# Norms split between three engines, joined products with C, and an earlier part of adj*x

### Which function is being tuned?

```python
h = relu(adj @ x @ gcn_w + gcn_b)
mu, var = h.mean(-1, keepdims=True), h.var(-1, keepdims=True)
h = (h - mu) * rsqrt(var + EPS) * ln_g + ln_b          # norm "h"
xz = h @ w_in;  xc, z = xz[:, :256], xz[:, 256:]
u = silu(causal_conv4(xc) + conv_b)
dbc = u @ w_xp                                          # dt (8), B (16), C (16)
dt = softplus(dbc[:, :8] @ w_dt + b_dt);  A = -exp(A_log)
hst = exp(dt * A) * hst + dt * B * u                    # scan over the rows, 16 states
y = (hst @ C + u * D_skip) * silu(z)
x = layernorm(x + y @ w_out)                            # norm "o"
```

### What does the change do?

GpSimd no longer does the additions and products of a norm, only the power; VectorE makes var + EPS and -mean behind the statistics, and ScalarE multiplies -mean with the power, one column of four at a time, before it applies the norm. The product with C of a GpSimd turn is one instruction over both halves (128x1024, C broadcast over the halves) that waits for both; before, each half had its own instruction and wait. The second half of chunk 2's adj*x (matmuls 48 to 95) stood in turns 9 to 12 of chunk 0; it now stands before turn 0.

```diff
@@ -1529,11 +1529,12 @@
             at[0] = 0
             hbuf, nr1 = cut(CH), cut(CH)
             wink = cut(K * DI).rearrange("p (k d) -> p k d", k=K)
-            z2_pairs = [[cut(CH) for _ in range(NH)] for _ in range(4)]
-            cwb = [z2_pairs[0][0], z2_pairs[0][1]]
-            cw_all = z2f[:, at[0] - 8 * CH:at[0] - 6 * CH].rearrange("p (d k) -> p d k", k=K)
+            wide = [cut(NH * CH) for _ in range(4)]
+            cw_all = wide[0].rearrange("p (d k) -> p d k", k=K)
             first = [xs2[:, i * CH:(i + 1) * CH] for i in range(8)]
-            w_pairs = z2_pairs + [first[2:4], first[6:8]]
+            wide += [xs2[:, i * CH:(i + NH) * CH] for i in (2, 6)]
+            wide = [w.rearrange("p (h t) -> p h t", h=NH) for w in wide]
+            w_pairs = [[w[:, h, :] for h in range(NH)] for w in wide]
             residual = first[4:6]
             osb = qf[:, 0:CH]
             h_all = qf[:, CH:2 * CH + K - 1]
@@ -1694,6 +1695,10 @@
                     nc.scalar.activation(hbuf, PB[:, :], ACT.Relu).then_inc(m["h_rdy"], 1)
                 elif step == "hn":
                     act.wait_ge(m["hrstd"], k + 1)
+                    for q in range(4):
+                        last = nc.scalar.activation(hnb[:, q:q + 1], hnb[:, q:q + 1], ACT.Identity, scale=mst[:, 1, q:q + 1])
+                    last.then_inc(m["hnb_rdy"], 1)
+                    act.wait_ge(m["hnb_rdy"], k + 1)
                     for q in range(4):
                         last = nc.scalar.activation(hbuf[:, q * P:(q + 1) * P], hbuf[:, q * P:(q + 1) * P], ACT.Identity,
                                                     scale=mst[:, 1, q:q + 1], bias=hnb[:, q:q + 1])
@@ -1781,19 +1786,18 @@
             def act_out(act, c):
                 act.wait_ge(m["orstd"], c + 1)
                 for q in range(4):
+                    last = nc.scalar.activation(onb[:, q:q + 1], onb[:, q:q + 1], ACT.Identity, scale=mst[:, 3, q:q + 1])
+                last.then_inc(m["onb_rdy"], 1)
+                act.wait_ge(m["onb_rdy"], c + 1)
+                for q in range(4):
                     last = nc.scalar.activation(osb[:, q * P:(q + 1) * P], osb[:, q * P:(q + 1) * P], ACT.Identity,
                                                 scale=mst[:, 3, q:q + 1], bias=onb[:, q:q + 1])
                 last.then_inc(m["o_rdy"], 1)
 
-            def pool_norm(pool, k, mv4, nb, i, ready, powered, done):
+            def pool_power(pool, k, i, ready, done):
 
                 pool.wait_ge(ready, k + 1)
-                nc.gpsimd.tensor_tensor(mst[:, i, :], mv4[:, :, 1], lnc[:, 0, :], ALU.add).then_inc(powered, 1)
-                nc.gpsimd.tensor_tensor(nb[:, :], mv4[:, :, 0], lnc[:, 1, :], ALU.mult).then_inc(powered, 1)
-                pool.wait_ge(powered, 3 * k + 2)
-                nc.gpsimd.tensor_tensor(mst[:, i + 1, :], mst[:, i, :], neg_half[:, 0:4], ALU.pow).then_inc(powered, 1)
-                pool.wait_ge(powered, 3 * k + 3)
-                nc.gpsimd.tensor_tensor(nb[:, :], nb[:, :], mst[:, i + 1, :], ALU.mult).then_inc(done, 1)
+                nc.gpsimd.tensor_tensor(mst[:, i + 1, :], mst[:, i, :], neg_half[:, 0:4], ALU.pow).then_inc(done, 1)
 
             def pool_dtu(pool, k):
                 o = own(k)
@@ -1822,26 +1826,24 @@
                 if t >= 2 and is_pool(t - 2):
                     s = t - 2
                     pool.wait_ge(c_in[s % BUFS], 16 * (s // BUFS + 1))
-                    for h in range(NH):
-                        pool.wait_ge(m["kept"], NH * s + h + 1)
-                        w = w_pairs[pair(s)][h]
-                        nc.gpsimd.tensor_tensor(w, w, cs_[s % BUFS], ALU.mult).then_inc(m["prod_p"], 1)
-
-            def bn_of(seq, buf, i, mv4, ready):
+                    pool.wait_ge(m["kept"], NH * s + NH)
+                    w = wide[pair(s)]
+                    nc.gpsimd.tensor_tensor(w, w, cs_[s % BUFS].unsqueeze(1).broadcast_to([P, NH, CH]), ALU.mult)\
+                        .then_inc(m["prod_p"], NH)
+
+            def bn_of(seq, buf, i, mv4, nb, row, ready):
 
                 for q in range(4):
                     seq(nc.vector.bn_stats(bn[:, i + q, :], buf[:, q * D:(q + 1) * D]))
-                    ins = nc.vector.bn_aggr(mv4[:, q, :], bn[:, i + q, :])
-                    if q < 3:
-                        seq(ins)
-                    else:
-                        ins.then_inc(ready, 1)
+                    seq(nc.vector.bn_aggr(mv4[:, q, :], bn[:, i + q, :]))
+                nc.vector.tensor_scalar(nb[:, :], mv4[:, :, 0], -1.0, None, ALU.mult)
+                nc.vector.tensor_scalar(mst[:, row, :], mv4[:, :, 1], EPS, None, ALU.add).then_inc(ready, 1)
 
             def dve_prep(dve, seq, k, step):
                 o = own(k)
                 if step == "stats":
                     dve.wait_ge(m["h_rdy"], k + 1)
-                    bn_of(seq, hbuf, 0, mvs, m["hvar"])
+                    bn_of(seq, hbuf, 0, mvs, hnb, 0, m["hvar"])
                 elif step == "a":
                     for h in range(NH):
                         dve.wait_ge(m["sp_p"], NH * k + h + 1)
@@ -1890,7 +1892,7 @@
                     dve.wait_ge(m["o_out"], 16 * c)
                 nc.vector.tensor_tensor(osb, PB[:, :], residual[c % 2], ALU.add).then_inc(m["o_read"], 1)
                 dve.wait_ge(m["o_read"], c + 1)
-                bn_of(seq, osb, 4, omv4, m["ovar"])
+                bn_of(seq, osb, 4, omv4, onb, 2, m["ovar"])
 
             out_c = out.rearrange("(c q p) d -> c p q d", q=4, p=P)
 
@@ -1973,6 +1975,7 @@
                             pe_ax(pe, 2, 12 * (i - 3), 12 * (i - 2))
                     for k, step in [s for t in range(-4, 0) for s in steps(PE_STEPS, t)]:
                         pe_prep(pe, k, step)
+                    pe_ax(pe, 2, 48, 96)
                     for t in range(TN):
                         c, n = t // S, t % S
                         for s in sums_at(t):
@@ -1982,7 +1985,7 @@
                         for k, step in steps(PE_STEPS, t):
                             pe_prep(pe, k, step)
                         for step, ahead, lo, hi in AX_PARTS:
-                            if n == step and c + ahead < NC and (c + ahead > 2 or lo >= 48):
+                            if n == step and c + ahead < NC and c + ahead > 2:
                                 pe_ax(pe, c + ahead, lo, hi)
                     for s in sums_at(TN) + sums_at(TN + 1) + sums_at(TN + 2):
                         pe_sum(pe, s)
@@ -2020,21 +2023,18 @@
 
                 @block.gpsimd
                 def _(pool):
-                    nc.gpsimd.memset(lnc[:, 0, :], EPS).then_inc(m["lnc_rdy"], 1)
-                    nc.gpsimd.memset(lnc[:, 1, :], -1.0).then_inc(m["lnc_rdy"], 1)
-                    pool.wait_ge(m["lnc_rdy"], 2)
-                    pool_norm(pool, 0, mvs, hnb, 0, m["hvar"], m["hpow"], m["hrstd"])
+                    pool_power(pool, 0, 0, m["hvar"], m["hrstd"])
                     pool_dtu(pool, 0)
                     for t in range(TN):
                         c, n = t // S, t % S
                         pool_main(pool, t)
                         if n == 0 and c + 1 < NC:
-                            pool_norm(pool, c + 1, mvs, hnb, 0, m["hvar"], m["hpow"], m["hrstd"])
+                            pool_power(pool, c + 1, 0, m["hvar"], m["hrstd"])
                         if n == 15 and c + 1 < NC:
                             pool_dtu(pool, c + 1)
                         if n == 14 and c:
-                            pool_norm(pool, c - 1, omv4, onb, 2, m["ovar"], m["opow"], m["orstd"])
-                    pool_norm(pool, NC - 1, omv4, onb, 2, m["ovar"], m["opow"], m["orstd"])
+                            pool_power(pool, c - 1, 2, m["ovar"], m["orstd"])
+                    pool_power(pool, NC - 1, 2, m["ovar"], m["orstd"])
 
                 @block.vector
                 def _(dve):
```

More of the change, by code:

```diff
@@ L1237, in build @@
                  "prod_v prod_p summed yz_rdy o_ps o_read ovar orstd o_rdy o_out osb_free A_rdy "
-                 "x_out x_back cw_in wk_rdy stage_rdy bc_out sp_p sp_a zs_rdy bias_rdy hpow opow lnc_rdy").split()
+                 "x_out x_back cw_in wk_rdy stage_rdy bc_out sp_p sp_a zs_rdy bias_rdy hnb_rdy onb_rdy").split()
         m = {n: sem("m_" + n) for n in names}
```

### What does the profiler show before the change?

The page is one execution under the profiler, slowest core; times in us unless marked ns, Lnnn a source line. Parts: engine busy times, 40 slices in busy tenths (PEclk is TensorE's granted clock), DMA queues, the critical chain, the costliest instruction groups (busy, mean ns, idle before and its releaser), DMA issues.

```text
span 1149.6 us, 14512 instructions
## 1 busy us (share of the span) xinstructions
PE 1011.1 (88%) x4814; PEld 513.8 (45%) x4814; DVE 823.0 (72%) x1408; ACT 590.8 (51%) x1206; POOL 555.0 (48%) x551
## 2 busy tenths in 40 slices
PE   4786789999989999999977899999999999887573
PEld 3454455554445555554433343544444443433231
DVE  4768998992087654443117797898989899898984
ACT  3557777881034111111155657676666767666531
POOL 0000000000021010000019899999999999999993
PEclk9676799999999999999998999999999999998887
DMA  8748888980000000000213344343444344444431
GB/s 279 248 150 291 289 294 290 312 282 1 1 1 10 1 1 1 1 1 1 92 49 100 124 124 157 124 145 118 147 150 139 132 134 142 130 145 132 147 128 47
DMA packets 65680, 145.38 MB, mean 126 GB/s; under 512 B 8889, under 2 KB 13761, under 8 KB 65473
## 3 DMA queue, kind: packets, MB, share of 16 engines
q1 hardware_dynamic: 65600, 144.41, 38.4%
HBM read 139.67 MB, written 4.72 MB: 126 GB/s over the span
## 4 chain that ended last, share of the span: by engine, by line
PE 27%; POOL 11%; issue 8%; DVE 4%; ACT 1%; DVEq 0%; POOLq 0%; ACTq 0%
PE bank L1668 12%; PE bank L906 8%; POOL z L1820 6%; PE bank L1638 3%; POOL z L1828 2%; POOL xs L1820 1%; DVE bank L1867 1%; PE bank L1653 1%; PE bank L1679 1%; PE bank L1644 1%; POOL xs L1828 1%; DVE z L1867 1%; POOL big L1804 1%; DVE z L1874 0%; POOL mst L1794 0%
## 5 line engine op out<-in xcount | busy, mean ns | idle before, releaser
L1668 PE MATMUL bank<-z,ident 128*128 128x512 f32 x368 | 185.6, 638 | 32.6 <-DVE z L1874 25.7
L1820 POOL TENSOR_TENSOR z<-big 128x512 f32<-128x512 f32 x152 | 189.6, 1282 | 0.6 <-PE bank L1668 0.2
L906 PE MATMUL bank<-big,z 128*128 128x512 fp8e4 x768 | 173.3, 379 | 1.0 <-PEq L313 1.0
L525 PE MATMUL bank<-z,big 128*128 128x388 bf16 x1024 | 169.5, 327 | 0.4 <-DVE z L818 0.4
L476 PE MATMUL bank<-big,z 128*128 128x512 fp8e4 x672 | 161.5, 386 | 0.2 <-DVE big L730 0.2
L1778 ACT ACTIVATE bank<-big,alog 128x512 f32<-128x512 f32 x224 | 145.6, 685 | 19.6 <-DVE z L1848 10.7
L580 ACT ACTIVATE z<-z 128x1024 f32<-128x1024 uint32 x128 | 134.7, 1054 | 39.4 <-DVE q_mem L659 39.1
L1867 DVE TENSOR_TENSOR_SCAN bank<-bank,state,z 128x512 f32<-128x512 f32 x94 | 116.5, 1280 | 29.3 <-POOL z L1820 11.7
L730 DVE CAST big<-bank 128x1024 fp8e4<-128x1024 bf16 x96 | 117.1, 1221 | 27.3 <-PE bank L500 26.0
L525 PEld LDWEIGHTS bank<-z,big 128*128 128x128 fp8e4 x1024 | 99.1, 97 | 70.4 <-issue 0.7
L1668 PEld LDWEIGHTS bank<-z,ident 128*128 128x128 f32 x368 | 71.8, 202 | 127.1 <-issue 59.1
(11 more groups left out here) (238 smaller groups left out, 1324.4 us busy)
## 6 DMA issues: line engine op xcount, KB each, us to landing
z<-in_adj_dram SPq DMA_DIRECT2D x128, 512.0 KB, 4.9
big<-bc_rows SPq DMA_DIRECT2D x256, 256.0 KB, 3.5
x_rows<-xs SPq DMA_DIRECT2D x1, 2048.0 KB, 9.0
xs<-x_rows SPq DMA_DIRECT2D x8, 256.0 KB, 3.8
out_dram<-q_mem SPq DMA_DIRECT2D x8, 256.0 KB, 3.2
z<-in_L_gnn_conv_w_dram SPq DMA_DIRECT2D x1, 512.0 KB, 4.4
bc_rows<-big SPq DMA_DIRECT2D x7, 64.0 KB, 3.1
win<-in_L_gnn_w_in_dram SPq DMA_DIRECT2D x1, 256.0 KB, 2.7
```

Source lines behind the costliest of these rows:

```text
L525: last = nc.tensor.matmul(row_bank(r)[:, 0:ZW], at8[:, r, jb, :], z2[:, jb, 0:ZW], start=(jb == 0), stop=(jb == T - 1))
L906: last = nc.tensor.matmul(l3_bank(k)[:, :], z1[:, jb, part * D:(part + 1) * D], at8[:, 4 * k:4 * k + 4, jb, :], start=(i == 0), stop=(i == ...
L1668: nc.tensor.matmul(Y[h][:, :], ident[:, :], w_pairs[pair(t)][h], start=first_of_chunk(t), stop=last_of_chunk(t)).then_inc(m["summed"], 1)
L1820: nc.gpsimd.tensor_tensor(w_pairs[pair(t)][h], own(c)["dtu"][h], bs[t % BUFS], ALU.mult)\
```

### How fast was the old version?

| | before |
|---|---|
| median of 3 runs | 1149.91 us (1149.82 to 1151.16) |
| the profiled execution's own time | 1151.3 us |
| its span in the profile | 1149.6 us |
| TensorE (PE) busy | 1011.1 us, 88% |
| VectorE (DVE) busy | 823.0 us, 72% |
| ScalarE (ACT) busy | 590.8 us, 51% |
| GpSimd (POOL) busy | 555.0 us, 48% |
| chain that ended last | PE 27%, POOL 11%, issue 8%, DVE 4% |

### What was predicted before the run?

GpSimd was taken to bound the end and, with TensorE, the middle chunks. Gains of 5 (last two chunks), 7 (five middle chunks) and 3 us (early adj*x), less 1, made 14 us: 1136 us, 8 in 10 between 1126 and 1146.

### What happened to the run time?

Run time went up by 1.6%.

The changed kernel takes 1166.62 us (median of 4 runs, 1166.53 to 1174.84) against 1150.2 us before in the same comparison: the ratio is 1.0158, with a 95% interval of 1.012 to 1.0195. The forecast was 1136 us, that is, faster than before. The profiled execution took 1166.53 us, with a span of 1164.2 us.

The account below looks back on a forecast made before the run.

Parts of the forecast that it names:

- VectorE gets two small operations per norm and ScalarE four, with a wait; both have room.: In each norm: VectorE and ScalarE can take over GpSimd's small operations; VectorE is 86.44 to 92.19% busy.
- GpSimd sets the pace at the end, and shares it with TensorE in the middle: From about 600 us: 2.8 us less GpSimd work per chunk saves 5 us in the last two chunks, 7 in five others.
- Joining two products: GpSimd's products with C: saves about 0.2 us each, 8 times a chunk, 1.6 us.
- The early adj*x: Chunk 0: 48 matmuls, 10.8 us, move into TensorE's 13.0 us wait before the first transposition; 3 us gained.
- The longer ScalarE part of each norm costs about 1 us, at the last norm above all.: ScalarE's extra steps in each norm: a loss of about 1 us, subtracted from the sum of gains.
- The way to the other side that was named: Joined product waits for both halves, transposition for ScalarE's steps: 0.5 us lost per chunk, 1154 us; over 0.2% slower: 0.07.

### Why was the prediction wrong?

The main cause: in the new division of the norm, VectorE's small operation with a constant, which makes -mean, is held up by GpSimd's running products. It takes 1.9 us (median over the output's norms; 2.97 and 4.16 us in the last two chunks) where the same operation takes 0.17 us beside an idle GpSimd, and VectorE's scan of the turn stands behind it. With a reduction of the same size in its place (sign and EPS left out) it took 0.157 us, and the kernel 1155.7 us in place of 1166.6. The second cause is ScalarE's four new column operations, 0.85 us in front of each norm: without them alone the kernel took 1161.6 us. Without both it took 1148.9 us, against 1151.1 before in the same comparison; with the norms as before and the rest of the change in place 1150.5 us, against 1149.8 before. So the new norms make the loss.

The Trainium skill, page "SBUF — State Buffer", section "Who interferes with whom", states that a VectorE operation with a constant can enter a mode that uses the port pair shared with GpSimd, that whoever comes second then waits, and that on this chip a reduction never contends. The traces agree: 1.9 us against 0.157 us with GpSimd running beside both.

Point by point:

- "VectorE gets two small operations per norm and ScalarE four, with a wait; both have room." This is the step that failed. It was judged by busy shares (VectorE 86 to 92% of the windows). But statistics, norm, next statistics and gate are one serial stretch that goes from VectorE to ScalarE and back (the gate is VectorE's product with silu(z) that ends a chunk), and what is put into it lengthens it whatever the shares: it went from 21.7 to 23.8 us per chunk. And the price of VectorE's operation was taken as small without a row that showed one of its form beside a busy GpSimd.
- "GpSimd sets the pace at the end, and shares it with TensorE in the middle", so that 2.8 us less GpSimd work per chunk would bring 12 us. This failed too. GpSimd lost 17.6 us in all, but with both new costs out of the norm a chunk still took 66.8 us, against 66.0 before, and GpSimd's waiting for ScalarE's copies of the scan's state rose from 5.8 to 20.3 us between 700 and 1000 us. The joined product is one part of this (next point); the other is seen with the joined product kept in both kernels: taking GpSimd's three small operations out of each norm (546.1 to 537.0 us busy) left a chunk at 66.8 us in place of 66.5; VectorE's two new operations, even as reductions, stand in the serial stretch, which took 22.0 against 21.7 us. Even in the last two chunks, where TensorE has room, 0.5 and 0.8 us came of the 2.5 us each. So, it seems, another chain is about as long as GpSimd's work was, and the busy share of 97 to 99% hid it. By GpSimd's waits it runs through VectorE's scans and ScalarE's copies of the state; in the kernel before, a wait of up to 1.4 us about once a chunk for that copy was the sign of it. How far TensorE, 97% busy in the middle chunks, takes part there was not isolated, and no run has the products separate and both new costs out of the norm, so whether the lighter norm pays there stays open.
- Joining two products was to save 0.2 us each, 1.6 us a chunk. This failed too. One joined product saves 0.15 us (2.31 us up to the next instruction, against 2.46), but of two kernels that differ in it alone, both with the norms as before and the early adj*x, the one with the joined product has middle chunks of 66.54 us, the other of 65.97 us. This 0.6 us lies between the gate and the next norm (44.8 against 44.2 us), and GpSimd's waiting for the state copies, which the joined product needs of both halves, is 13.8 us against 6.0 us between 700 and 1000 us. In the whole time the two are not apart (1150.5 and 1149.3 us). With the norms moved, undoing the joined product alone brought nothing (1168.3 us): that part of a chunk became 0.7 us shorter, but VectorE's held operation went from 1.9 to 2.5 us, and the part from the norm to the gate became 0.5 us longer.
- The early adj*x was to bring 3 us. It brought 2.8 us up to the gate of chunk 0, 1.9 us up to that of chunk 4; alone it gave a ratio of 0.9981 (0.9958 to 1.0003). TensorE's wait in front of the first transposition was filled (13.0 us fell to 3.0), and this term was about right up to there, but alone it shortened the whole kernel by 2 us at most.
- "The longer ScalarE part of each norm costs about 1 us, at the last norm above all." It was mis-sized: it costs about 0.75 us in every chunk, 5 us in all.
- The way to the other side that was named (1154 us) had its losses in the joined product's wait for both halves and in TensorE's queue, 0.5 us per chunk net. The first was real, 0.6 us in a middle chunk with the norms as before, but not the cause here: undone alone it brought nothing back. TensorE's wait for the transposition had not grown; the loss came in through VectorE, which wasn't among its steps.

### What carries over to other kernels?

An engine that is 98% busy need not set the pace alone, as another chain of about the same length can run beside it: before taking work off it, follow one period through every engine that hands it its inputs, and put nothing new into that round. An operation that moves from GpSimd to VectorE must be chosen by its form: beside a busy GpSimd, a 128x4 operation with a constant cost 1.9 us and a reduction of the same size 0.16 us. And a small operation's price is read beside the work that will run next to it, not from an idle stretch.

### What did the runs show of the hardware that was not expected?

VectorE's held operation does not get in between two GpSimd instructions that follow each other: near the end it began at 1129.44 us, during a GpSimd product that ended at 1131.13, and ended only at 1133.60, after two more GpSimd instructions that were back to back. GpSimd stopped at 1133.58 only because its next instruction, the power, needed VectorE's result. The Trainium skill, page "SBUF — State Buffer", section "Summary: rules for kernel authors", states that the second to issue is blocked until the first finishes. Taken for the one GpSimd instruction that ran, this would end the wait at 1131.13 us. The trace differs, and the measurement decides: 4.16 us, over the ends of three GpSimd instructions, up to its pause. In the records GpSimd's next instruction begins 0.03 us before the one before it ends (1131.10 against 1131.13), so there was no moment between them at which GpSimd was idle.

A ScalarE operation on 128x1 took 282 ns (median), and on 128x128 478 ns: four columns cost 0.85 us, half of the norm's own four operations (1.65 us).
